# Places and PSUM banks in the attention loop, the same in every group

**Profiler page.** The page is one execution under the profiler, slowest core; times in us unless marked ns, Lnnn a source line. Parts: engine busy times, 40 slices in busy tenths (PEclk is TensorE's granted clock), DMA queues, the critical chain, the costliest instruction groups (busy, mean ns, idle before and its releaser), DMA issues.

```text
span 1458.2 us, 28211 instructions
## 1 busy us (share of the span) xinstructions
PE 1291.6 (89%) x9518; PEld 803.3 (55%) x9519; DVE 891.1 (61%) x1661; ACT 830.6 (57%) x1754; POOL 639.6 (44%) x810
## 2 busy tenths in 40 slices
PE   6788888999889998989888777999999999999990
PEld 3444233333333333333333336999999999999980
DVE  4577899888999999999999878721111111111115
ACT  4666888888888998889988753211111111111114
POOL 3244444544556555565555513333333333333335
PEclk9999999999999999999999999999999999999995
DMA  3765832113331123311351414666666666666647
GB/s 122 170 159 131 269 46 45 22 24 44 45 44 24 23 44 45 44 29 16 44 102 59 145 59 133 180 177 180 181 180 181 181 181 181 181 180 181 181 109 234
DMA packets 100403, 166.81 MB, mean 114 GB/s; under 512 B 12400, under 2 KB 67568, under 8 KB 100304
## 3 DMA queue, kind: packets, MB, share of 16 engines
q1 hardware_dynamic: 86672, 146.87, 37.7%
q0 software_dynamic: 13632, 18.69, 8.1%
HBM read 130.76 MB, written 34.77 MB: 114 GB/s over the span
## 4 chain that ended last, share of the span: by engine, by line
PE 61%; DVE 15%; issue 12%; POOL 5%; ACT 4%; DMA 2%; SPq 0%; POOLq 0%; ACTq 0%; DVEq 0%
PE ps L1356 17%; PE ps L1372 16%; PE ps L1252 10%; DVE negmax L1867 8%; PE ps L1224 7%; PE ps L1206 6%; PE ps L1161 2%; ACT wfc L1023 2%; POOL wfc L929 1%; ACT ps L1041 1%; PE ps L1345 1%; PE ps L1418 1%; POOL mres L805 1%; POOL mparts L809 1%; POOL mparts L803 1%
## 5 line engine op out<-in xcount | busy, mean ns | idle before, releaser
L1867 DVE TENSOR_REDUCE negmax<-ps 128x1 f32<-128x1024 f32 x512 | 603.8, 1216 | 80.8 <-PE ps L1224 78.8
L1023 ACT ACTIVATE wfc<-ps 128x512 f32<-128x512 f32 (+3 forms) x768 | 385.6, 541 | 63.9 <-PE ps L1206 55.9
L1094 ACT ACTIVATE wfc<-ps 128x512 f32<-128x512 f32 x142 | 84.8, 597 | 422.8 <-PE ps L1356 422.8
L1356 PEld LDWEIGHTS ps<-yx,wfc 128*128 128x128 f32 x2272 | 265.3, 192 | 4.1 <-issue 0.8
L1356 PE MATMUL ps<-yx,wfc 128*128 128x128 f32 x2272 | 266.8, 276 | 0.0
L1372 PE MATMUL ps<-arena,wfc 128*128 x1136 | 257.3, 380 | 0.8 <-issue 0.6
L917 POOL DMA_INDIRECT expert_out<-wfc,rt x71 | 112.5, 1584 | 300.9 <-DVE wfc L1798 289.5
L1224 PE MATMUL ps<-arena 96*128 96x512 bf16 x704 | 217.6, 385 | 20.5 <-ACT wfc L1023 8.1
L1041 ACT ACTIVATE ps<-ps,negmax 128x512 f32<-128x512 f32 (+3 forms) x256 | 210.8, 823 | 32.0 <-DVE negmax L1867 30.2
L1372 PEld LDWEIGHTS ps<-arena,wfc 128*128 128x128 f32 x1136 | 210.3, 190 | 27.1 <-issue 1.5
L837 POOL TENSOR_TENSOR wfc<-wfc,causal 128x512 f32<-128x512 f32 x128 | 163.2, 1275 | 139.4 <-ACT wfc L1023 62.7
(11 more groups left out here) (213 smaller groups left out, 1208.4 us busy)
## 6 DMA issues: line engine op xcount, KB each, us to landing
wfc<-in_L_ffn_w_fc SPq DMA_DIRECT2D x71, 1024.0 KB, 5.3
arena<-qk_parts SPq DMA_DIRECT2D x132, 128.0 KB, 5.5
qk_parts<-x SPq DMA_DIRECT2D x32, 384.0 KB, 2.8
arena<-in_L_ffn_w_proj SPq DMA_DIRECT2D x8, 1024.0 KB, 8.2
wfc<-qk_parts SPq DMA_DIRECT2D x60, 128.0 KB, 5.7
expert_out<-rt SPq DMA_DIRECT2D x3, 1408.0 KB, 11.3
yx<-in_L_attn_content SPq DMA_DIRECT2D x8, 512.0 KB, 4.4
x<-in_L_attn_content SPq DMA_DIRECT2D x1, 4096.0 KB, 15.6
```

The lines of the kernel that those rows point to most:

```text
L1023: nc.scalar.activation(et_sb[b % NET][:, hl, q0:512], bank[:, q0:512], ACT.Exp).then_inc(s_expB, 1)
L1094: nc.scalar.activation(hidT[s][:, 4 * hf:4 * hf + 4, :], bk(1 + hf).rearrange("p (c t) -> p c t", c=4), ACT.Gelu).then_inc(s_ge, 1)
L1356: ins = nc.tensor.matmul(bk(1 + hf)[:, c * P:(c + 1) * P], w1[s][:, kc * FF + (4 * hf + c) * P:kc * FF + (4 * hf + c + 1) * P], xsT[:, kc, :],
L1867: nc.vector.tensor_reduce(negmax[:, hl % 2, i:i + 1], ps[:, b:b + 2, :], AX.XY, ALU.max, negate=True).then_inc(s_max, 1)
```

**Timings so far.**

- time, median of 3: 1463.38 us (1460.56 to 1465.29)
- profiled execution, its own time: 1459.96 us
- its span: 1458.2 us
- granted TensorE clock, mean: 0.976
- busy: PE, DVE, ACT, POOL: 1291.6, 891.1, 830.6, 639.6 us

**Reference program.**

```python
x = layernorm(content)
Q, K, V = (x @ W reshaped to (b, n, 16, 16) for W in (Wq, Wk, Wv))
scores = jnp.einsum('bqhd,bkhd->bhqk', Q, K) / math.sqrt(HEAD_DIM)
alpha = jax.nn.softmax(scores, axis=-1)
alpha = jnp.where(causal, alpha, jnp.zeros((), dtype=alpha.dtype))
Y = jnp.einsum('bhqk,bkhd->bqhd', alpha, V).reshape(b, n, d)
x = content + layernorm(Y)
...
x = x + layernorm(ffn(layernorm(x)))
```

**Change tried.** Before, the place of every chunk, burst, turn and corner sum follows from a formula (chunks evenly over the 32 units, a corner sum one unit after its pair), and the bank of every ring user is chosen by an estimate of when banks come free, so that it differs from group to group. After it, tables give a chunk and a corner sum a place in quarters of a unit, and a burst one in units, the same in every group; the maxima's turn stands at 10, 18, 26 and 34 instead of 9, 17, 25 and 33, the blocks of a head come in another order, and the steps of the layer norms have other places. Tables also give each ring user its bank, the same in every group, except in the last 8 units of the last group and behind them, where the estimate chooses as before. The chunks, bursts and turns of the last group keep their old places. GpSimd gets waits on its own semaphores after six of its steps. The parts left out of the diff are more of these waits, calls of `due_out` in place of `due`, and the older loops that the new functions replace.

```diff
@@ -357,9 +357,9 @@
         NBU = len(BURSTS)
         NCH = NBU * GH
         NCO = HQ * GH
-        ROWS = (3, 4, 2, 5, 1, 6, 0, 7)
-        LAG_C = 1
-        LAG_M, LAG_E, LAG_B = 9, 10, 9
+        ROWS = (3, 5, 2, 6, 0, 4, 1, 7)
+        LAG_B = 9
+        STEPS = 4
         NPC = 1
 
         def diagonal(b):
@@ -378,8 +378,19 @@
             return 0 if hf else i * P
 
         NDG = sum(diagonal(b) for b in range(NBU))
-        BURST_IN_8 = (4, 8, 10)
-        at_chunk = [U + LAG_B + (U * c + NBU) // NCH for c in range(NCH)]
+        CHUNK_AT = (165, 165, 166, 169, 171, 173, 175, 178, 185, 187, 188, 192, 195, 196, 198, 199,
+                    202, 203, 205, 207, 212, 213, 221, 229, 234, 234, 236, 244, 247, 248, 251, 251,
+                    254, 257, 258, 258, 261, 262, 264, 266, 268, 272, 273, 275, 275, 279, 285, 285)
+        BURST_AT = (45, 49, 51, 54, 56, 61, 63, 65, 67, 70, 71, 73)
+        at_chunk = [x // STEPS for x in CHUNK_AT]
+
+        END_CHUNK = [STEPS * (U + LAG_B + (U * c + NBU) // NCH) + (c % 3 != 0) for c in range(NCH)]
+        END_BURST = [U + LAG_B + 8 * (b // 3) + (4, 8, 10)[b % 3] for b in range(NBU)]
+
+        def chunks_in(p, k, step):
+
+            return [(c, p - g) for g in range(p - 2, p) for c, x in enumerate(END_CHUNK if g == NGR - 1 else CHUNK_AT)
+                    if STEPS * U * g + x == STEPS * (U * p + k) + step]
 
         def chunk_of(b, hl):
 
@@ -394,12 +405,17 @@
             return sum(is_corner(x) for x in range(k))
 
         at_mask = [at_chunk[chunk_of(b, GH - 1)] for b in range(NBU)]
-        at_piece = [U + LAG_B + 8 * (b // 3) + BURST_IN_8[b % 3] for b in range(NBU)]
-        assert all(at_piece[NPC * b] >= at_mask[b] + 2 for b in range(NBU))
+        at_piece = list(BURST_AT)
+        assert all(at_piece[NPC * b] > at_mask[b] for b in range(NBU))
         ends = [max(b for b in range(NBU) if BURSTS[b][1] == hf) for hf in HALVES]
-        at_poc = [at_piece[NPC * b + NPC - 1] + 1 for b in ends]
-        at_turn = [x + 2 for x in at_poc]
-        at_norm = list(at_turn)
+        at_poc = [at_piece[NPC * b + NPC - 1] + x for b, x in zip(ends, (1, 1))]
+        at_turn = [y + x for y, x in zip(at_poc, (1, 4))]
+        at_norm = [y + x for y, x in zip(at_turn, (1, 0))]
+        end_mask = [END_CHUNK[chunk_of(b, GH - 1)] // STEPS for b in range(NBU)]
+        end_piece = list(END_BURST)
+        end_poc = [end_piece[b] + 1 for b in ends]
+        end_turn = [x + 2 for x in end_poc]
+        end_norm = list(end_turn)
 
         def segments(b, piece):
 
@@ -411,15 +427,30 @@
                 out.append(("d", up - P, up))
             return out
 
-        at_m = [QT * hl + LAG_M for hl in range(GH)]
+        at_m = [10, 18, 26, 34]
         at_parts = [QT * hl + QT for hl in range(GH)]
-        at_ex = [QT * hl + LAG_E for hl in range(GH)]
-        at_corner = [x + LAG_C for x in range(U)]
+        at_ex = [x + 1 for x in at_m]
+        CORNER_AT = (7, 51, 12, 12, 23, -31, 32, 64, 40, 65, 48, 92, 52, 44, 61, 47,
+                     68, 62, 75, 60, 84, 71, 93, 81, 101, 114, 107, 98, 117, 128, 126, 157)
+
+        def corner_at(g, x):
+
+            return STEPS * (x + 1) + 2 if U * g + x < PRO else CORNER_AT[x]
+
+        def corners_in(p, k, step):
+
+            return [(x, p - g) for g in range(p - 1, p + 1) for x in range(U)
+                    if is_corner(x) and STEPS * (U * g) + corner_at(g, x) == STEPS * (U * p + k) + step]
+
         AT_VH = U - 2
 
         def due(at, k):
 
             return [(n, x // U) for n, x in enumerate(at) if x % U == k]
+
+        def due_out(at, end, p, k):
+
+            return [x for x in due(at, k) if p - x[1] != NGR - 1] + [x for x in due(end, k) if p - x[1] == NGR - 1]
 
         def live(p, back):
 
@@ -439,10 +470,10 @@
 
             return not isinstance(p, int) or FIRST_LN <= p < NGR
 
-        STEADY = {7: ("bn_y", 0), 8: ("bn_y", 1), 9: ("var_y", 0), 18: ("bn_x", 0), 19: ("bn_x", 1), 20: ("var_x", 0)}
-        ROOT_Y, ROOT_X = 10, 21
-        SCALE_X = (26, 28)
-        SCALE_Y, ADD_Y = (12, 13), (13, 15)
+        STEADY = {0: ("bn_y", 0), 2: ("bn_y", 1), 3: ("var_y", 0), 17: ("bn_x", 0), 18: ("bn_x", 1), 19: ("var_x", 0)}
+        ROOT_Y, ROOT_X = 4, 20
+        SCALE_X = (22, 24)
+        SCALE_Y, ADD_Y = (8, 13), (10, 14)
         at_bn_y, at_var_y, at_root_y, at_add = (0, 38), (1, 39), (1, 39), (3, 41)
         at_bn_x, at_var_x, at_root_x, at_scale = (4, 44), (5, 45), (5, 45), (7, 46)
         at_first = [1 + 6 * i for i in range(IN_TAIL)]
@@ -528,16 +559,27 @@
             out = []
             for x in range(PRO, (NGR + 2) * U):
                 p, k = divmod(x, U)
-                chunks = [(x, ("chunk", p - back, c)) for c, back in due(at_chunk, k) if live(p, back)]
-                out += chunks[:1]
-                out += [(x, ("turn", p - back, j)) for j, back in due(at_turn, k) if live(p, back)]
-                out += chunks[1:]
+                def chunks(step):
+                    return [(x, ("chunk", p - back, c)) for c, back in chunks_in(p, k, step) if live(p, back)]
+
+                out += chunks(0)
+                out += [(x, ("turn", p - back, j)) for j, back in due_out(at_turn, end_turn, p, k) if live(p, back)]
+                out += chunks(1)
                 out += [(x, ("pair", p, k))] if live(p, 0) else []
                 out += [(x, ("maxima", p - back, hl)) for hl, back in due(at_m, k) if live(p, back)]
+                out += chunks(2) + chunks(3)
             return out
 
         RING = ring_entries()
         KEPT = {"turn": 2.75, "chunk": 1.5, "maxima": 1.0, "pair": 2.0, "corner": 3.0}
+        PAIR_IN = (0, 2, 5, 0, 0, 2, 4, 0, 2, 4, 0, 5, 2, 5, 1, 3,
+                   5, 2, 3, 1, 3, 0, 5, 3, 1, 5, 3, 5, 1, 5, 4, 0)
+        CHUNK_IN = (6, 0, 6, 6, 2, 3, 4, 4, 4, 6, 0, 0, 1, 4, 0, 1,
+                    0, 5, 6, 0, 5, 2, 0, 0, 2, 1, 0, 3, 0, 3, 6, 2,
+                    3, 2, 6, 4, 5, 6, 4, 2, 3, 3, 2, 6, 5, 6, 6, 2)
+        TURN_IN = (4, 0)
+        MAXIMA_IN = (4, 2, 0, 1)
+        IN = {"pair": PAIR_IN, "chunk": CHUNK_IN, "turn": TURN_IN, "maxima": MAXIMA_IN}
         LOW_ENDS = NGR * U - QT
 
         def ring_banks():
@@ -550,13 +592,15 @@
                 kind = what[0]
                 if kind == "pair":
                     corner = is_corner(what[2])
-                    two = [(b, b + 1) for b in range(6 if x < LOW_ENDS else 3)]
+                    two = [(b, b + 1) for b in range(3)]
                     mine = min(two, key=lambda t: (max(until[t[0]], until[t[1]]), until[t[0]] + until[t[1]]))
                     kept = KEPT["corner" if corner else "pair"]
                 else:
-                    free = range(7) if x < LOW_ENDS else range(4, 7)
-                    mine = (6,) if what == ("turn", NGR - 1, 1) else (min(free, key=lambda b: until[b]),)
+                    mine = (6,) if what == ("turn", NGR - 1, 1) else (min(range(4, 7), key=lambda b: until[b]),)
                     kept = KEPT[kind]
+                if x < LOW_ENDS:
+                    b = IN[kind][what[2]]
+                    mine = (b, b + 1) if kind == "pair" else (b,)
                 bank[what], user[what] = mine[0], [last[b] for b in mine]
                 for b in mine:
                     last[b], until[b] = what, x + kept
@@ -772,6 +816,7 @@
                 pool.wait_ge(s_p2, n + 1)
                 pool.tensor_tensor(parts[n % 8][:, 2, :], resid[n % 2], parts[n % 8][:, 1, :],
                                    ALU.subtract).then_inc(s_p3, 1)
+                pool.wait_ge(s_p3, n + 1)
 
             pool.wait_ge(s_const, NCONST)
 
...
@@ -999,6 +1048,31 @@
                     act.wait_ge(s_rsy, m + 1)
                 nc.scalar.mul(yx[:, t, :], yx[:, t, :], rstd[:, 0, j:j + 1]).then_inc(s_ysc, 1)
 
+            def exps(p, u, k, step):
+                for c, back in chunks_in(p, k, step):
+                    if not live(p, back):
+                        continue
+                    g = p - back
+                    bank = bk(ring_bank("chunk", g, c))
+                    act.wait_ge(s_ST, NCH * g + c + 1)
+                    b, hl = divmod(c, GH)
+                    q0 = first_query(b)
+                    wait_pos(act, s_pv, NBU * g + b - NET + 1)
+                    nc.scalar.activation(et_sb[b % NET][:, hl, q0:512], bank[:, q0:512], ACT.Exp).then_inc(s_expB, 1)
+
+            def corner_sums(p, u, k, step):
+                for x, back in corners_in(p, k, step):
+                    if not live(p, back):
+                        continue
+                    g, (hl, j) = p - back, divmod(x, QT)
+                    i, b = ROWS[j], pair_bank(g, x)
+                    if corners(x) == 0:
+                        wait_pos(act, s_dt, g - 2)
+                    act.wait_ge(s_max, U * g + x + 1)
+                    part = ps[:, b:b + 2, :].rearrange("p b n -> p (b n)")[:, (i + 1) * P:N]
```

(57 more changed lines are left out.)

**After the run.** The kernel after takes 1435.61 us in the median of 4 runs (1433.17 to 1440.23), the kernel before 1462.85 us in the median of 4 (1460.56 to 1465.29). The forecast was 1446 us, in a range of 1430 to 1466.

What follows compares the result with a forecast made beforehand. The prediction took engines waiting for each other through PSUM banks in the attention loop as the bound: of 44 us of VectorE's waiting, four tenths, 17 us, would go, giving 1446 us, range 1430 to 1466.

Steps and rivals of the forecast that it cites:

- VectorE's waiting as the gauge: Attention loop: engines wait for each other through PSUM banks; VectorE waits 29.4 us in 400 for a pair's second matmul.
- the experts would not move: Last stretch, from 900 us on: its 558 us keep their order and cost.
- the ceiling of the gain: Attention loop: VectorE's waiting, 29.4 of 400 us, bounds the gain; over roughly 600 us of full stage 44 us.
- the share of the waiting that goes: Attention loop: four tenths of the 44 us of VectorE's waiting is won, 17 us.
- the next limit: Attention loop: PE and ACT, at 90% busy too, limit next, so only four tenths is taken.
- The three waits it named: Attention loop, per 400 us: VectorE for pairs 29.4, PE for corner sums 25.2, turn's weight load for POOL's split 23.4 us.
- The other side that it named: Attention loop: uneven places bunch work, ACT or PE stalls each group, 0.7 us net loss, 14 groups, 1473 us; slower 0.19.

**Why the prediction was right in direction and range, and near in size partly by luck.**

**The main cause.** The 27 us (1462.85 to 1435.61 us, ratio 0.9825) come from the attention loop, where a unit fell from 1.408 to 1.347 us between 300 and 700 us because the engines wait less for one another: in these 400 us VectorE waited 21.4 us for pairs instead of 29.4, and TensorE 7.2 us for corner sums instead of 25.2. None of the parts that were tried alone gives this; it comes from places and banks that are fitted to each other. Put back one at a time in the changed kernel, the estimated banks cost 140 us (1576.12 us), the old places of the corner sums 35 us (1471.1 us) and the old places of the layer norms some 14 us (1449.8 us). Put alone into the kernel before, GpSimd's added waits made 1465.49 us, the later turn of the maxima with these waits 1485.03 us, and a searched table of banks with these waits 1482.36 us: all slower than the kernel before, which took 1460.08 to 1460.41 us beside them.

**VectorE's waiting as the gauge: right.** The prediction took the loop for one of engines that wait for each other through the banks, and measured what could be won by VectorE's waiting for pairs. In the ten kernels this wait goes with the time, with one exception, the later turn of the maxima. The table has the profiled execution's own time and that wait between 300 and 700 us:

| kernel | us | VectorE's waiting for pairs |
|---|---|---|
| the change | 1435.65 | 21.4 |
| layer norms at old places | 1443.02 | 24.0 |
| before | 1459.96 | 29.4 |
| before, with GpSimd's waits | 1468.12 | 30.0 |
| corner sums at old places | 1472.87 | 33.1 |
| before, with a later turn | 1487.76 | 33.5 |
| old places, a searched table | 1482.31 | 37.0 |
| before, with a searched table | 1483.35 | 38.5 |
| old places, estimated banks | 1503.45 | 48.1 |
| new places, estimated banks | 1578.12 | 75.3 |

TensorE's waiting for corner sums before transposed scores doesn't go with it: 25.2 us in the kernel before, 25.4 with the later turn alone, 11.8 with the corner sums put back, and not in the list at all with the searched table in the kernel before. That the experts would not move was right, too: the stretch of 558 us at the end had 517.95 us of PE before and 517.82 after.

**That wait as all that can be won: not right.** The prediction took VectorE's waiting for pairs as the ceiling of the gain. The loop became 21.5 us shorter, and only 7.6 of them are that wait (78.8 to 71.2 us in the whole execution). Between 300 and 700 us it fell from 0.104 to 0.072 us a unit, half of the 0.061 us that a unit became shorter; outside of that stretch it did not fall. VectorE's waits for the results of bursts and turns gave 7.3 us, and reductions that follow each other more closely 6.6. The Trainium skill, "VectorE: DVE Perf Modes", section "The TRN2 errata", gives 120 cycles plus one for each element at 0.96 GHz for a source in PSUM, which for 1024 elements is an estimate of 1.19 us. The trace agrees nearly for one reduction, 1.216 us in the mean, the same before and after. Where they stand in a row it is less, and the trace decides: four together took 4.61 us, 1.15 us each.

**The term that was mis-sized: the share of the waiting that goes.** The prediction took 44 us of waiting and let four tenths of it be won, 17 us, with the reason that PE and ACT at 90% would be the next limit. Of the wait that it counted 7.6 us went, less than half of that; the profiled spans differ by 24.3 us and the medians by 27, by gaps that the sum did not have. So that 1446 us was only 10 us off is in part luck. The reason was wrong, too: between 400 and 500 us PE's busy time went from 89.85 to 95.70 us and ACT's from 90.32 to 91.45. A busy share of 90% in a loop of engines that wait for each other was not a limit. At 95% PE is the busiest of them after the change.

**The three waits it named: all fell, but not each by its own remedy.** Corner sums went from 25.2 to 7.2 us, the turn's weight load from 23.4 to 3.8, VectorE from 29.4 to 21.4. The turn of the maxima one unit later, with GpSimd's added waits, lost 25 us (21 of them its own), as TensorE then stood 35 times 0.37 us before the next transposed score, whose bank the turn had. There was little to win by it: the 23.4 us were a weight load's, mostly beside running matmuls, and TensorE itself had stood 3.0 us. Banks that keep transposed scores away from corner sums, in the kernel before, did remove the 25.2 us, and TensorE waited 26.0 us for maxima instead.

**The other side that it named: a real danger, that did not come about.** It feared that bunched places stall the loop and make 1473 us. With the new places and banks given out by the old estimate the time was far worse, 1576.12 us. The largest wait of TensorE there was before pairs for ScalarE's exponentials, 34.1 us of 400 where the change has 2.8. In the one looked at closely, an exponential stands behind a corner sum of 0.98 us and holds the bank that the next pair wants, and TensorE waits 2.07 us, the longest of these waits. Some 0.09 of the 0.29 us that a unit took longer is TensorE's own busy time, at a granted clock of 0.96 instead of 1.00; why the clock was lower is open. With the places of the formulas and the same estimate it was 1501.46 us. So the new places lose 75 us under estimated banks and win 44 us under tables (1479.23 us with old places and a searched table, 1435.61 us with the change). The last comparison is between two tables, each made for its own places; how good a table can be for the old places stays open.

**Same in every group: not what pays.** The kernel at 1576.12 us and the one at 1501.46 us give each user the same bank in every group counted, too.

The Trainium skill, "Perfetto Trace Analysis", section "Optimization Strategy", says that the same gap repeating on an engine that should be saturated can mean that there isn't enough SBUF or PSUM for the next tile. By that rule one would look for more banks or smaller tiles. The trace agrees that TensorE's gaps are waits for readers of banks, but the number of banks never changed in these runs: with the same seven the kernel took from 1435.61 to 1576.12 us, by order and assignment and the clock that went with them. What an eighth bank would bring, no run shows.

What stays open: how the remaining gain divides between the places of transposed scores, of bursts and the order of the blocks. They were not put back one by one.

**What to carry to other kernels.**

Where several engines hand PSUM banks around in one loop and each is near 90% busy, look for a bank whose next user stands right behind its last one in program order, with other work of the releasing engine between. Where that other work waits, in the end, for the next user, it is a closed loop and not only a wait. Here order and banks had to be chosen together, for the same steady period; a part of such a schedule tried alone said little of the whole, and had the other sign. Judge a try by the idle time of an engine that every unit of the loop goes through (VectorE here), not by the largest wait that it removes. And ask of a weight load's wait how much of it the matmul engine itself stood idle.

**What the runs showed of the hardware.**

Semaphore waits of GpSimd on its own last instruction, added after five kinds of its steps (the text of the change says six), went with 0.2% more time (ratio 1.0023, interval 1.0004 to 1.0042), on an engine that is busy 44% of the span. Six of the ten executions had a mean granted clock of 0.968 to 0.971, as had three of fourteen of the kernel before, and that can be all of it.

Reductions of 1024 elements from PSUM on VectorE take 1.22 us each by their records, and four in a row 4.61 us: one starts before the record of the last has ended.
